# Loads of the prologue regrouped between two queues, row stores issued from ScalarE, in a fused perceiver layer

## What was changed

SyncE's list: the first half of group 1 is split between SyncE and ScalarE; context rows of groups 0 and 1 change places with quarter loads; bv and Wv go to ScalarE's queue; the four last-row loads of a group become one; the first token list is loaded ahead of group 15's rows. Stores of row pairs 0 to 3 are issued by ScalarE, 4 to 7 by SyncE as before, each pair in one transfer. VectorE takes the maximum of the scores ahead of a transpose, and two transposes of the prologue change places with other work. The logs' loads are issued by GpSimd, the four scalar functions come at the end of step 1 (VectorE's part in step 2), and the Exp table is loaded ahead of the first exponential. `ctx_project(1, 0, 1)` comes behind the scores, as in later steps.

```diff
# gpsimd
+            for k, name in enumerate(("log_mix", "log_scale")):
+                pool.dma_start(logs[:, k:k + 1], a["L0_attn_" + name].partition_broadcast(P)).then_inc(S["logs_ld"], 16)
             rstd_x(0)
...
# sync
             def load_last(g, b):
-                for j in range(BG):
-                    sp.dma_start(ctx_last[j * T:(j + 1) * T, b, :],
-                                 c_in[bass.ds(g * BG + j, 1), CF, :].to_broadcast([T, D])).then_inc(last_row_ld[b], 16)
+                sp.dma_start(ctx_last[:, b, :],
+                             c_in[bass.ds(g * BG, BG), CF:C, :].to_broadcast([BG, T, D])).then_inc(last_row_ld[b], 16)
...
             sp.wait_ge(S["ctxT_r"], 1)
-            for j in range(2):
-                load_by_feature(1, 0, j)
+            load_by_feature(1, 0, 0)
+            load_ctx(0, 0)
+            load_last(0, 0)
             sp.wait_ge(S["ctxT_r"], 2)
             for j in range(2):
                 load_by_feature(1, 1, j)
-            load_ctx(0, 0)
-            load_last(0, 0)
-            sp.dma_start(bv[:], ...).then_inc(S["bv_ld"], 16)
-            sp.dma_start(Wv[:], ...).then_inc(S["w_ld"], 16)
-            load_ctx(1, 1)
-            load_last(1, 1)
             sp.wait_ge(S["ctxT_r"], 3)
             for j in range(2):
                 load_by_feature(2, 0, j)
+            load_ctx(1, 1)
+            load_last(1, 1)
...
+            W2_AT = (3, 5, 7, 9, 11, 13, 14, 15)
...
+                if g == NG - 1:
+                    load_tokens(0)
                 next_group(g, g % 2)
...
-                if g >= 3 and g % 2:
-                    load_w2(g // 2 - 1)
+                if g in W2_AT:
+                    load_w2(W2_AT.index(g))
                 if g == NG - 1:
-                    load_tokens(0)
-                if g % 2 and g >= 7:
                     keep((g - 7) // 2)
-                if g == NG - 2:
-                    load_w2(NG // 2 - 1)
...
# vector
+            ctx_turned(0, 1)
             whole(0, 0)
             fraction(0, 0)
-            ctx_turned(0, 1)
             next_stats(1)
...
-            ctx_turned(1, 0)
             whole(0, 2)
             fraction(0, 2)
+            ctx_turned(1, 0)
...
+                score_max(s - 1)
                 ctx_turned(s, 1)
                 if s >= 3:
                     inverse_sumB(s - 3)
                     weights(s - 3)
-                score_max(s - 1)
...
+                if s == 2:
+                    scalars()
                 inverse_sumA(s - 1)
...
-                if s == 1:
-                    scalars()
# scalar
-            act.activation(sumA[:], ident[:, 0:1], ACT.Sin)
+            load_table(ACT.Sin, 0)
+            act.dma_start(Wq[:], ...)    # bq, Wqk too: from behind the Wkr copy to ahead of it
             act.wait_ge(S["wkr_mm"], 2)
             act.mul(Wkr[:, 1, :], pT[1][:, 0:D], INV_2PI).then_inc(S["wkr_half"], 1)
+            act.wait_ge(S["ctxT_r"], 1)
+            for q in range(P // T):
+                act.dma_start(*quarter_by_feature(1, 0, 1, q)).then_inc(by_feature_ld[0], 16)
...
+            def keep(q):
+                act.wait_ge(S["prob_r"], q + 1)
+                act.dma_start(by_token[bass.ds(2 * q * P, 2 * P), :].rearrange("(i p) r -> p i r", i=2),
+                             rows_out[:, 2 * (q % 2):2 * (q % 2) + 2, :]).then_inc(rows_st[q % 2], 16)
...
             turn(0, 2)
+            act.dma_start(bv[:], ...).then_inc(S["bv_ld"], 16)
+            act.dma_start(Wv[:], ...).then_inc(S["bv_ld"], 16)
+            turn(0, 3)
             queries(0)
+            sine(0, 0, 2)
             act.activation(khat_last[:], last_frac, ACT.Sin, scale=TWO_PI).then_inc(S["khat_last_r"], 1)
-            turn(0, 3)
-            sine(0, 0, 2)
             sine(0, 0, 3)
...
                 turn(s, 0)
+                if s == 1:
+                    load_table(ACT.Exp, 1)
                 xnT_copy(s)
                 first_exp(s - 1)
...
-                if s == 1:
-                    scalars()
...
                 queries(s)
+                if s % 2 and 7 <= s < NG - 1:
+                    keep((s - 7) // 2)
                 sine(s, s % 2, 1)
...
                 if s == 1:
+                    scalars()
                     act.wait_ge(S["b1_tr"], 1)
# tensor
             for s in range(1, NG):
                 ctx_project(s, 0, 0)
-                if s == 1:
-                    ctx_project(s, 0, 1)
                 scores(s - 1)
...
                 xn_T(s)
-                if s >= 2:
-                    ctx_project(s, 0, 1)
+                ctx_project(s, 0, 1)
```

More of the change, by code:

```diff
@@ L254, in perceiver_layer @@
         CTX_LOADS = CC
-        W_LOADS = 4
+        W_LOADS = 3
         made_at = {}
@@ L365, in masks @@
                 made(pool.memset(unpicked[:], UNPICKED))
-                made_at["masks"] = n[0]
-            def own_parts():
                 made(pool.memset(own_part[:], 0.0))
@@ L372, in own_parts @@
                     keep(own_part[j * T:(j + 1) * T, :], [[-1, T]], 0, 1, ALU.not_equal, 1.0)
+                made_at["masks"] = n[0]
+            def own_parts():
                 pool.wait_ge(S["scal_dve"], 3)
@@ L442, in last_value @@
                 at_least(pool, S["oT_tr"], g)
-                pool.wait_ge(last_row_ld[g % 2], 16 * BG * (g // 2 + 1))
+                pool.wait_ge(last_row_ld[g % 2], 16 * (g // 2 + 1))
                 pool.wait_ge(S["rsumA_r"], g + 1)
@@ L485, in _ @@
                 if s == 1:
-                    pool.wait_ge(S["bv_ld"], 16)
+                    pool.wait_ge(S["bv_ld"], 2 * 16)
                     add_bv(0)
@@ L589, in _ @@
                 load_by_feature(1, 1, j)
-            load_ctx(0, 0)
-            load_last(0, 0)
-            sp.dma_start(bv[:], a["L0_xattn_bv"].partition_broadcast(P)).then_inc(S["bv_ld"], 16)
-            sp.dma_start(Wv[:], rows(a["L0_xattn_Wv"])).then_inc(S["w_ld"], 16)
-            load_ctx(1, 1)
-            load_last(1, 1)
             sp.wait_ge(S["ctxT_r"], 3)
@@ L618, in keep @@
                 sp.wait_ge(S["prob_r"], q + 1)
-                for i in range(2):
-                    sp.dma_start(by_token[bass.ds((2 * q + i) * P, P), :], rows_out[:, 2 * (q % 2) + i, :]
-                                 ).then_inc(rows_st[q % 2], 16)
+                sp.dma_start(by_token[bass.ds(2 * q * P, 2 * P), :].rearrange("(i p) r -> p i r", i=2),
+                             rows_out[:, 2 * (q % 2):2 * (q % 2) + 2, :]).then_inc(rows_st[q % 2], 16)
             def stream_w1(j):
@@ L639, in load_tokens @@
                     sp.wait_ge(tokens_st[i], 16 + 32 * ((pairs + 1 - i) // 2))
-                    sp.wait_ge(rows_st[i], 16 + 32 * ((pairs + 1 - i) // 2))
+                    sp.wait_ge(rows_st[i], 16 + 16 * ((pairs + 1 - i) // 2))
                 for j in blocks or range(FIRSTS[w], FIRSTS[w] + WAVES[w][1]):
@@ L956, in residual_out @@
                 v.wait_ge(S["gelu_r"], g + 1)
-                v.wait_ge(rows_st[g // 2 % 2], 16 + 32 * (g // 4))
+                v.wait_ge(rows_st[g // 2 % 2], 16 + 16 * (g // 4))
                 if g == 0:
@@ L1217, in _ @@
             act.wait_ge(S["consts"], made_at["ident"])
-            act.activation(sumA[:], ident[:, 0:1], ACT.Sin)
+            load_table(ACT.Sin, 0)
+            act.dma_start(Wq[:], rows(a["L0_xattn_Wq"])).then_inc(S["wq_ld"], 16)
+            act.dma_start(bq[:], col(a["L0_xattn_bq"]), allow_slow_non_contiguous=True).then_inc(S["wq_ld"], 16)
+            act.dma_start(Wqk[0:H, :], a["L0_attn_W_q"]).then_inc(S["wqk_ld"], 16)
+            act.dma_start(Wqk[H:2 * H, :], a["L0_attn_W_k"]).then_inc(S["wqk_ld"], 16)
             act.wait_ge(S["wkr_mm"], 2)
             act.mul(Wkr[:, 1, :], pT[1][:, 0:D], INV_2PI).then_inc(S["wkr_half"], 1)
[L1221 to L1224, removed]
+            act.wait_ge(S["ctxT_r"], 1)
+            for q in range(P // T):
+                act.dma_start(*quarter_by_feature(1, 0, 1, q)).then_inc(by_feature_ld[0], 16)
             def scalars():
@@ L1319, in _ @@
             turn(0, 0)
+            turn(0, 1)
             act.dma_start(X[:, 2:4, :], x_v[:, 2:4, :]).then_inc(S["xnext_ld"], 16)
-            turn(0, 1)
             xnT_copy(0)
             sine(0, 0, 0)
-            act.dma_start(logs[:, 0:1], a["L0_attn_log_mix"].partition_broadcast(P)).then_inc(S["logs_ld"], 16)
-            act.dma_start(logs[:, 1:2], a["L0_attn_log_scale"].partition_broadcast(P)).then_inc(S["logs_ld"], 16)
             sine(0, 0, 1)
             turn(0, 2)
+            act.dma_start(bv[:], a["L0_xattn_bv"].partition_broadcast(P)).then_inc(S["bv_ld"], 16)
+            act.dma_start(Wv[:], rows(a["L0_xattn_Wv"])).then_inc(S["bv_ld"], 16)
+            turn(0, 3)
             queries(0)
+            sine(0, 0, 2)
             act.wait_ge(S["last_fr"], 4)
             act.activation(khat_last[:], last_frac, ACT.Sin, scale=TWO_PI).then_inc(S["khat_last_r"], 1)
-            turn(0, 3)
-            sine(0, 0, 2)
```

(4 more changed lines are left out.)

## The computation

```python
x = x + xattn(layernorm(x), ctx)      # x (64, 32, 256), ctx (64, 257, 256)
x = x + attn(layernorm(x))
x = x + ffn(layernorm(x))

# xattn: one head over the context; Q = x Wq + bq, K = ctx Wk + bk, V = ctx Wv + bv
K_hat = cos(K @ Wr + br)
out   = softmax(Q @ K_hat.T) @ V

# attn: each token sees its top 8 earlier tokens by x.x; q, k of 32 features
score = where(A < 0.5, -1e9, q @ k.T / sqrt(32))
blended = mix * x + (1 - mix) * (softmax(score) @ x)     # mix = sigmoid(log_mix)
out = gelu(blended * gain + bias) * (softplus(log_scale) + 0.01)

# ffn: top-1 of 8 experts
e = argmax(x @ Wr);  out = max(softmax(x @ Wr)) * (gelu(x @ W1[e] + b1[e]) @ W2[e] + b2[e])
```

## Baseline

| | |
|---|---|
| median of 3 runs | 441.24 us (440.82 to 441.98) |
| profiled execution: own time, span | 440.72 us, 438.6 us |
| busy: PE, PEld, DVE, ACT, POOL | 93%, 65%, 57%, 58%, 54% of the span |
| TensorE busy in 0 to 60 us | 48.8 of 60 us |
| TensorE busy in 60 to 220 us | 160.0 of 160 us |
| TensorE busy in 220 to 300 us | 70.7 of 80 us |
| TensorE busy in 300 to 360, 360 to 438 us | 60.0 of 60, 69.4 of 78 us |
| granted clock in 30 to 40, 40 to 50, 50 to 60 us | 0.91, 0.75, 1.00 |
| transfer engines' mean busy share in 20 to 30, 30 to 40, 40 to 50 us | 0.91, 0.63, 0.96 |

### Profiler output for the unedited kernel

How to read it: one execution, slowest core, us unless ns; L and a number is a source line. 1 busy time by engine, 2 the same in 40 slices (tenths; PEclk the granted TensorE clock), 3 DMA queues, 4 the chain that set the end, 5 groups by cost and what they waited for, 6 DMA issues and landing times.

```text
span 438.6 us, 10438 instructions
## 1 busy us (share of the span) xinstructions
PE 408.8 (93%) x3121; PEld 282.9 (65%) x3121; DVE 248.6 (57%) x808; ACT 255.2 (58%) x582; POOL 235.1 (54%) x458
## 2 busy tenths in 40 slices
PE   7975999999999999999998889988999999999991
PEld 7433445455455554554444677878999999999991
DVE  2635678879889888888988665650221212222210
ACT  1384677988888888888878756342323242424240
POOL 0751557767788887887868677442223232323110
PEclk9997999999999999999999999998999999999997
DMA  9696979796888997989999625874965656564000
GB/s 175 154 281 169 252 226 275 184 278 175 252 152 202 271 205 196 226 203 274 184 295 319 231 79 171 256 237 125 343 206 191 201 179 218 173 226 165 26 0 2
DMA packets 119450, 87.46 MB, mean 199 GB/s; under 512 B 78622, under 2 KB 109088, under 8 KB 119268
## 3 DMA queue, kind: packets, MB, share of 16 engines
q1 hardware_dynamic: 111460, 75.96, 63.9%
q0 software_dynamic: 3744, 9.46, 6.5%
q10 hardware_dynamic: 4192, 1.38, 1.6%
HBM read 79.15 MB, written 8.53 MB: 200 GB/s over the span
## 4 chain that ended last, share of the span: by engine, by line
PE 76%; DMA 8%; DVE 4%; SPq 3%; issue 3%; POOL 2%; ACT 2%; POOLq 0%; ACTq 0%; DVEq 0%
PE pT L1500 16%; PE pK L1513 15%; PE pT L1475 10%; PE pK L1475 10%; PE b L1420 4%; PE b L1659 4%; DMA f_row<-rows_by_token,token_i 3%; PE b L1619 3%; PE b L1554 3%; DMA token_i<-tokens_by_expert 3%; PE b L1598 3%; SPq L575 2%; PE b L1648 2%; PE b L1581 2%; DMA tokens_by_expert<-token_now,place 1%
## 5 line engine op out<-in xcount | busy, mean ns | idle before, releaser
L1272 ACT ACTIVATE XF<-pT,b_now 128x128 f32<-128x128 f32 x184 | 52.6, 369 | 101.3 <-PE pT L1500 101.3
L1500 PEld LDWEIGHTS pT<-XF,stage 128*128 128x128 f32 x736 | 87.5, 195 | 1.8 <-issue 0.8
L1500 PE MATMUL pT<-XF,stage 128*128 128x128 f32 x736 | 88.6, 278 | 0.0
L1513 PE MATMUL pK<-W,XF 128*128 x368 | 84.6, 380 | 1.9 <-issue 1.3
L1513 PEld LDWEIGHTS pK<-W,XF 128*128 128x128 f32 x368 | 67.6, 190 | 10.5 <-issue 2.5
L1475 PE MATMUL pK<-stage,Wkr 128*128 128x512 f32 x128 | 62.2, 612 | 0.0
L1475 PE MATMUL pT<-stage,Wkr 128*128 128x512 f32 x128 | 60.4, 594 | 1.1 <-DVE stage L726 1.1
L415 POOL DMA_INDIRECT out_dram<-XF,token_i x23 | 23.1, 1005 | 67.7 <-DVE XF L913 65.7
L1247 ACT ACTIVATE stage<-stage 128x512 f32<-128x512 f32 x64 | 40.6, 636 | 12.7 <-DVE stage L787 12.5
L409 POOL DMA_INDIRECT f_row<-rows_by_token,token_i x23 | 23.8, 1035 | 44.0 <-DMA out_dram<-XF,token_i 31.5
L787 DVE TENSOR_TENSOR stage<-stage 128x512 f32<-128x512 f32 x64 | 46.9, 733 | 0.7
(11 more groups left out here) (196 smaller groups left out, 666.0 us busy)
## 6 DMA issues: line engine op xcount, KB each, us to landing
stage<-in_L_ffn_W_dram SPq DMA_DIRECT2D x23, 1024.0 KB, 5.2
stage<-in_ctx_dram SPq DMA_DIRECT2D x32, 512.0 KB, 5.2
XF<-in_ctx_dram SPq DMA_DIRECT2D x248, 64.0 KB
W<-in_L_ffn_W_dram SPq DMA_DIRECT2D x8, 1024.0 KB
rows_by_token<-rows_out SPq DMA_DIRECT2D x16, 256.5 KB
ctx_last<-in_ctx_dram SPq DMA_DIRECT2D x64, 32.0 KB, 4.4
X<-in_x_dram SPq DMA_DIRECT2D x1, 1536.0 KB, 8.8
tokens_by_expert<-no_token POOLq DMA_DIRECT2D x2, 576.0 KB, 4.9
```

The lines of the kernel that those rows point to most:

```text
L1272: ins = act.activation(f_hT[b][:, n * P:(n + 1) * P], pT[i][:, (n % 4) * P:(n % 4 + 1) * P], ACT.Gelu, bias=b1_now[:, b, n:n + 1])
L1500: mm = pe.matmul(pT[i][:, (n % 4) * P:(n % 4 + 1) * P], W1[q][:, c, n * P:(n + 1) * P], f_inT[:, q % 2, c * P:(c + 1) * P], start=c == 0, ...
L1513: mm = pe.matmul(p_out, f_hT[q % 2][:, n * P:(n + 1) * P], W2[:, bass.ds(e, 1), n, :].rearrange("p o d -> p (o d)"), start=n == 0, stop=n ...
```

## Measured

Run time went up by 1.4%.

| | before | after |
|---|---|---|
| median of 10 runs on the same chips | 442.65 us | 449.76 us |
| lowest to highest | 440.35 to 446.79 us | 444.50 to 451.06 us |
| ratio, 95% interval | | 1.0139 (1.0094 to 1.0184) |
| profiled execution: own time, span | 440.72, 438.6 us | 451.02, 448.9 us |
| TensorE busy in 0 to 60, 60 to 220, 220 to 300 us | 48.8, 160.0, 70.7 us | 51.7, 157.1, 70.9 us |

The changed kernel is slower by 1.4%, 6 to 7 us. Its profiled execution is one of its slowest; effects are read from its trace, their sizes from the ratios. A ratio compares fast runs alone, taken side by side, and so can differ from the quotient of two medians. The busy share of the transfer engines adds up the time of packets and can exceed 1.

The account below looks back on a forecast made before the run. TensorE was taken to bound nearly everywhere, never idle from 60 to 220 us. Prologue 4.5 plus first expert block 2.0 less ScalarE's stores 0.5 gave 6.0 us: 435.2 us, range 431.0 to 439.5.

Parts of the forecast that it names:

- The maximum comes ahead of a transpose of about 1.2 us: Prologue, first softmax: VectorE's maximum ahead of a transpose, counted together with the earlier Exp table load as 1.0 us gained.
- should land 3 to 5 us sooner: First expert block: token list issued ahead of the loads it stood behind at 228.30 us; 2.0 us gain counted.
- the wait of 3.1 us for gathered rows: First expert block: TensorE's wait for gathered rows, 3.1 us at most, taken to limit the token list's gain.
- The prologue, 4.5 us net: Prologue: 4.0 for earlier quarter loads, 1.0 for table load and maximum, 1.5 for the clock, less 2.0 us.
- 4.0 were counted: Prologue: third group's quarters land some 5 us earlier, so most of TensorE's 4.0 us wait for attention output goes.
- 1.5 were counted: Prologue: shorter gap, so the clock dip that stretched four projections from 1.88 to 3.02 us costs 1.5 us less.
- The 1.0 us for the table load and the maximum: Prologue: 1.28 us Exp table load moves into idle time and the maximum precedes a transpose; 1.0 us gain together.
- the 2.0 us taken back: Prologue: deducted because transfer engines are already 0.9 busy there and everything that follows is wanted sooner.
- ScalarE's stores, 0.5 us at a cost: First expert block term: ScalarE issues four more stores in a stretch with little slack; 0.5 us taken off the gain.
- strongest way to the other side: Stores delay ScalarE's sines 1 us or more in four steps, misordered loads lose prologue's gain: 443 us; slower given 0.06.

## Review

### Why the prediction was wrong

The forecast was 435.2 us (431.0 to 439.5), faster by 6.0; the kernel took 449.76 us, 1.4% slower than before.

The main cause is two reorderings, each of which puts an operation with a late input ahead of work that was ready: VectorE's maximum of the scores ahead of a transpose, in every step, and SyncE's first token list ahead of the last group's rows. With the maximum alone put back the kernel took 3.8 us less, with the token list alone put back 4.4 us less, and with both 8.0 us less, each uncertain by 2 to 3 us. What remains of the change then took 0.9958 of the kernel before (0.9925 to 0.9991). That small gain is weakly shown: two close relatives, one with the stores back on SyncE and one with the first W2 parts loaded a step later, took 0.9969 and 0.9999, and both intervals include 1.

1. **"The maximum comes ahead of a transpose of about 1.2 us", counted as part of a 1.0 us gain in the prologue.** This is the step that failed first. The line acts in all 15 steps, not in the prologue alone, and the transpose was not in the way of the maximum: in steady state VectorE had it done while it waited for TensorE's scores (0.45 us of wait left). Moved behind, it left VectorE idle 1.90 us in most steps and then pushed the chain to the attention output back, and steps went from 13.96 to 14.45 us. Put alone on the kernel before, this one edit made it slower by a ratio of 1.0123 (1.0043 to 1.0203, four runs), about 5.4 us, and its steps took 14.44 us. The prediction had read that TensorE never idles from 60 to 220 us and concluded that the change could gain nothing there; it did not ask what the change could cost there. That TensorE is always busy does not say how little slack VectorE has, which was busy 136 of those 160 us.

2. **The token list "should land 3 to 5 us sooner", for 2.0 us.** It was priced by the loads that it stood behind, but not by its own condition, the row number that VectorE computes. That number was written at 226.8 us before, and the list was issued at 228.30. In the changed kernel the number came at 230.10 and the issue 1.2 us later. By that distance the list could have gone out only some 0.3 us sooner before, an estimate. In the changed kernel it went out 3.0 us later than before, landed in 2.1 us, at about 233.4 instead of 235.2, and even that was worth nothing: GpSimd began the gather at 238.19 us, behind other work of its own. The bound was misread too: the wait of 3.1 us for gathered rows was at 297.35 us, for a later list. For the first block TensorE waited 1.49 us:

```profile
243.02 0.41 PE L1420 MATMUL pK<-ident,f_row 128*128 128x128 f32 x2 [1.49 <-DMA f_row<-rows_by_token,token_i]
```

   What was lost is larger: SyncE stood 6.0 us on the number with the rows of the last group, W2, the row store, b2 and W1 behind it, the transfer engines ran at a share of 0.07 for 8 us, and W1 then took 13.80 us instead of 7.8. TensorE's granted clock fell to 0.50 meanwhile. With only the list put back, the list and W1 were issued at nearly the same times, W1 landed in 7.0 us, the clock stayed at 1.00, and 4.4 us came back.

   The Trainium skill, "TensorE: Matmul & The Clock Gate", Part 1: The HAM clock gate, has two states, 1.2 and 2.4 GHz, with the low one as the default that activity lifts. The trace agrees in its levels, 0.50 and 1.00 of full speed; the value of 0.65 for 242 to 246 us is a mean over a stretch with a change in it (1.00 in its first us, 0.50 in its last two).

3. **The prologue, 4.5 us net.** Right in kind, too high in size. The quarters of the third group came sooner, but TensorE's wait fell by 2.6 us, from 4.01 to 1.42, where 4.0 were counted, and the clock gave 0.8 us back where 1.5 were counted (an estimate from the durations of the same products at either clock). The 1.0 us for the table load and the maximum was not measured by itself. Step 2 began 3.5 us ahead, against 6.5 counted before anything was taken back. Of that lead 1.5 us went in step 4, where VectorE waited 1.02 and 0.73 us for quarters, behind a stretch in which the transfer engines were full (share 1.13 in 60 to 70 us). By step 5 the lead had lost 1.8 us in all and was 1.7 us. So the 2.0 us taken back were near in size, but most of it fell due only in step 4. That these quarters came late because of the first W2 part is likely, not shown: with the W2 parts one step later the step took 13.95 us instead of 15.48, in one trace each, and the time showed no gain. And the kernel before with the maximum alone moved had a step 4 of 15.81 us with the old loads of the prologue.

4. **ScalarE's stores, 0.5 us at a cost, and the core of the "strongest way to the other side" (1 us or more in each of four steps).** Neither was seen. In the changed kernel the steps with a store took 14.37 to 14.42 us and those without 14.60 to 14.61. The same pattern, 14.38 to 14.42 and 14.60 to 14.61 us, stands in the kernel before with the maximum alone moved, whose stores are on SyncE. With both reorderings undone, moving the stores back to SyncE changed the ratio from 0.9958 to 0.9969 (0.9916 to 1.0021). The slow side came true, at 449.76 us even beyond the 443 us named, but by another way. The Trainium skill, "DMA: Bandwidth & Descriptors", Issuing engines are not separate DMA queues, says that transfers issued by different engines run on the same DMA engines. That no difference in time between the two homes of the stores was resolved fits this, but does not test it.

What stays open: how much of the second loss is the halved clock and how much the late W1, since no run had one without the other. The other parts of the change were not undone one by one.

### What to carry to other kernels

Before an operation is moved ahead in an engine's list, ask when its input is ready in the steady state, not only in the step that one wants to shorten. If it then waits, everything behind it waits too, and work that used to hide in that wait is laid bare; the tell-tale line is the engine's own wait at the moved operation (here from 0.4 to 1.9 us). The same holds in a queue of loads: put loads that need only memory ahead of one that needs a computed number.

### What the runs showed of the hardware

- A load that waited for a computed number also showed in the landing time of a load issued after the wait had ended. With SyncE held 6.0 us, the transfer engines ran at a share of 0.07 for 8 us, 3.7 MB then went out together, and the 1 MB load of the first W1 took 13.80 us; in the kernel before it took 7.8. With the maximum put back SyncE was held 2.6 us, the share was 0.08 and 0.19 in two stretches of 2 us, and W1 took 12.17 us. With the list alone put back it took 7.0 us.
- TensorE's granted clock halved in the changed kernel, from 1.00 in 242 to 243 us to 0.50 in 244 to 245. Ahead of the fall TensorE had been busy 2.56 of 4 us (238 to 242). The kernel before was busy 2.30 of 4 us in the same stretch and 2.98 in 242 to 246, and kept 1.00; what made the difference is not settled by these runs. With the list ahead and the maximum put back it fell too (0.50 in 244 to 248 us). With only the list put back it stayed at 1.00 from 236 to 260 us. With both put back it was 0.60 in 256 to 260 us, and with W2 later besides 0.70 in 236 to 240 us, so shorter falls come with the list behind the rows as well.
- The runs of one kernel spread by 1.5%, 440.35 to 446.79 us before, so a difference of 1.5 us could not be told from the times of 10 runs.
